# Deformable convolution inside a four-layer kernel: the first tile's images and offset terms are loaded before the offset stage's last stores, and the arena's buffers are placed anew

## The chip, the cores and the metric

The kernel runs on one core of one Trainium2 chip. The time is device time in microseconds (us) of one execution. The engines are TensorE (PE; its weight loads are shown as PEld), VectorE (DVE), ScalarE (ACT), GpSimd (POOL) and SyncE (SP). Here every transfer around the change is issued by SP, in program order, on one queue that 16 DMA engines serve.

## What is computed

The input x has 8 images of 32 channels and 128 by 128 pixels. Four layers follow each other, each as x = x + layer(norm(x)), where norm gives every channel of every image mean 0 and variance 1. The change concerns layer 1, the deformable convolution:

```python
off = conv2d(x, w_off, b_off, pad=1, dil=1)
off = jnp.clip(off, -1.0, 1.0)
...
samp = gather(y0, x0) * w00 + gather(y0, x0 + 1) * w01 + gather(y0 + 1, x0) * w10 + gather(y0 + 1, x0 + 1) * w11
out = jnp.einsum('bckhw,ock->bohw', samp, w_def.reshape(w_def.shape[0], C, K * K))
return out + b_def[None, :, None, None]
```

The offsets are clipped to -1 and 1, so each of the nine taps reads at most one pixel away from its place. Bilinear sampling then is a sum of the plain image and of differences of neighbouring rows and columns, each multiplied by the positive or the negative part of an offset, or by a product of two such parts.

## The kernel before

The eight images are worked on in two groups of four (`g`); a group's x stays in SBUF as 128 partitions, four images by 32 channels. The four layers run one after the other within a group, so what is described here happens twice per execution. The work buffers of all layers are cut out of one tile `arena`: each layer sets the cursor `cut` back to 0 and takes its buffers in order, so that a buffer of one stage lies on the bytes of another stage's buffers.

Layer 1 has two stages.

The **offset stage** goes over `N0` = 16 row tiles of eight rows. ACT writes normalised rows into `xq`, POOL forms the differences `D`, `E` and `F` (L801 to L806), and SP stores all of them as padded images in DRAM (`store_images`, L567). TensorE computes the offsets (L1157), and ACT and DVE clip them and split every value into three bf16 terms, series 0 for the offsets. For the products of two offsets TensorE swaps rows (`swap_offsets`, L1168), DVE multiplies (L1547, L1551), and a second series of three terms is made (L1533, L1538). SP stores the terms of series 0 to `offset_splits` and of series 1 to `product_splits` (`store_splits`, L577), and the positive and negative parts to `offset_halves` (`store_halves`, L584). In this loop SP's order is written out by hand: images two tiles ahead, then halves of tile i - 1, series 0 of tile i and series 1 of tile i - 1. After it SP stores the last row of two differences (L600) and waits until everything has landed.

A store of tile i goes to rows of DRAM that belong to four later row tiles and to one half of the rows: with `u = i % 2`, tiles 0 and 2 of the offset stage together hold what row tile 0 of the next stage needs for its images 0 and 1.

The **deformable stage** goes over the same 16 row tiles, and in each over units `b` = 0 to 3, one image each. A unit has six steps `t` of three products. TensorE spreads the bf16 terms over the partitions (`spread_coefs`, L1198) into a ring of three pairs of PSUM banks, and DVE multiplies two of the three products (L1603); POOL multiplies the third (L819) with coefficients that SP loads from `offset_halves` (`load_coefficients`, L627). The products lie in a ring `A` of eight buffers, the coefficients in a ring `cf` of six. TensorE sums products and the plain image with the weights (`sum_item`, L1224), in an order fixed ahead (`ITEMS`, `SUMMED`), a step or more behind the multiplications; at a unit's end ACT copies the sums out (L977). A unit's images come by nine loads (`load_images`, L615 and L619), the terms of two units by three loads (L639).

All engines wait on semaphores. `hold(engine, semaphore, value)` is a wait followed by an increment of a counter that nobody reads. In the deformable stage SP goes, for each unit, through: the terms (units 0 and 2 only), coefficient 0, the nine image loads, coefficients 1 to 5.

## Time and profile before

| | |
|---|---|
| median of 3 runs | 4081.46 us (4080.74 to 4097.63) |
| profiled execution | 4081.07 us, its span 4079.0 us |
| PE busy | 3535.1 us, 87% of the span |
| DVE busy | 3151.9 us, 77% |
| POOL busy | 2182.0 us, 53% |
| ACT busy | 677.7 us, 17% |

The span reaches from the first to the last instruction of the profiled execution; the time of that execution is 2.07 us longer. Busy shares are means over stages with different limits: what a stage waits for has to be read within the stage. The first group leaves the offset stage at about 400 us of the span, the second at about 2400 us.

### The profile page before, as it was taken

The page shows a single profiled execution, that of the slowest core. Times are in us where ns is not written, and L with a number is a line of the kernel's source. Part 1 is how long each engine was busy: PE and PEld are TensorE (multiplying, and loading weights), DVE is VectorE, ACT ScalarE, POOL GpSimd, SP SyncE. Part 2 cuts the span into 40 slices and gives each one's busy share as a digit, 9 for nine tenths or more (in the row PEclk, how much of TensorE's full clock was granted, in tenths as well). Part 3 has the DMA queues.
Part 4 walks back from the last instruction along what each step waited for, and adds up shares of the span by engine and source line. Part 5 has one row for each costly group of instructions (what it writes and reads, how often), then busy time and mean ns, then how long its engine had stood idle before and what let it go on. Part 6 is the DMA issues. An engine that isn't in the chain of part 4 may idle for free. (4 is left out here: it accounts for less than half of the span.)

```text
span 4079.0 us, 74104 instructions
## 1 busy us (share of the span) xinstructions
PE 3535.1 (87%) x24952; PEld 1089.9 (27%) x24952; DVE 3151.9 (77%) x3171; ACT 677.7 (17%) x747; POOL 2182.0 (53%) x1159
## 2 busy tenths in 40 slices
PE   4775899999999968996777749999999999599949
PEld 2232122222222223442222212222222222244423
DVE  5878788888888866777466868888888888477764
ACT  1365000000000021111424630000000000211114
POOL 3373677878777742220015627777877877322100
PEclk8987899999999989998888869999999999799979
DMA  5887999999999952000877869999999999401016
GB/s 162 210 315 262 299 318 312 309 317 316 310 316 311 320 180 62 24 24 0 231 218 217 327 240 315 312 308 306 314 318 315 313 308 314 148 24 30 6 41 184
DMA packets 294435, 933.69 MB, mean 229 GB/s; under 512 B 47323, under 2 KB 80163, under 8 KB 292259
## 3 DMA queue, kind: packets, MB, share of 16 engines
q1 hardware_dynamic: 293440, 931.38, 71.9%
q8 instruction: 88, 1.44, 0.1%
q10 hardware_dynamic: 864, 0.54, 0.0%
q14 instruction: 43, 0.33, 0.0%
HBM read 742.92 MB, written 153.41 MB: 220 GB/s over the span
## 5 line engine op out<-in xcount | busy, mean ns | idle before, releaser
L1603 DVE SCALAR_TENSOR_TENSOR arena<-ps,arena 128x1024 f32<-128x1024 f32 x1536 | 1789.8, 1216 | 284.4 <-PE ps L1198 221.6
L819 POOL TENSOR_TENSOR arena<-arena 128x1024 f32<-128x1024 f32 x768 | 1664.8, 2189 | 568.6 <-DMA arena<-padded_images 286.8
L1224 PE MATMUL ps<-arena,wq 128*32 128x512 f32 (+1 forms) x10752 | 1317.6, 601 | 0.0
L1198 PE MATMUL ps<-arena,sel 108*128 108x512 bf16 (+1 forms) x3072 | 840.5, 384 | 54.8 <-DMA arena<-product_splits 34.1
L1198 PEld LDWEIGHTS ps<-arena,sel 108*128 108x128 bf16 (+1 forms) x3072 | 205.5, 97 | 956.2 <-DVE arena L1603 562.4
L1224 PEld LDWEIGHTS ps<-arena,wq 128*32 128x32 f32 (+1 forms) x10752 | 272.1, 109 | 674.0 <-issue 621.6
L1269 PE MATMUL ps<-arena,conv1T 128*128 128x512 f32 x768 | 352.7, 621 | 106.0 <-POOL arena L474 83.4
L977 ACT ACTIVATE arena<-ps 128x512 f32<-128x512 f32 x128 | 76.6, 598 | 2070.0 <-PE ps L1224 2070.0
L1269 PE MATMUL ps<-arena,conv2T 128*128 128x512 f32 x768 | 334.8, 592 | 0.0
L469 POOL TENSOR_TENSOR arena<-arena 128x576 f32<-128x576 f32 x32 | 46.3, 1448 | 538.1 <-DVE arena L469 441.2
L1685 DVE TENSOR_TENSOR X<-ps,X 32x512 f32<-32x512 f32 x256 | 274.2, 1071 | 4.4
L785 POOL TENSOR_TENSOR X<-arena 128x1024 f32<-128x1024 f32 x32 | 77.7, 2428 | 322.4 <-DVE arena L1515 322.4
L1269 PEld LDWEIGHTS ps<-arena,conv1T 128*128 128x128 f32 x768 | 151.8, 200 | 306.2 <-issue 278.6
L1157 PE MATMUL ps<-arena,woffT 32*32 32x512 f32 x4608 | 187.2, 672 | 35.4 <-ACT arena L918 25.3
L1141 PE MATMUL ps<-arena,w0S 96*32 96x512 f32 x1536 | 181.5, 627 | 20.3 <-issue 18.2
L1269 PEld LDWEIGHTS ps<-arena,conv2T 128*128 128x128 f32 x768 | 145.9, 190 | 183.7 <-issue 183.7
L1168 PE MATMUL ps<-arena,swap 128*128 128x512 bf16 x192 | 71.5, 530 | 124.0 <-DVE arena L1538 124.0
L1324 DVE BATCH_NORM_STATS2 bnst<-X 128x6 f32<-128x512 f32 (+1 forms) x256 | 161.7, 678 | 15.9 <-DMA X<-in_x_dram 14.2
L1309 PE MATMUL ps<-arena,w3S 96*32 96x512 bf16 x2304 | 142.3, 392 | 34.5 <-DMA arena<-arena 30.5
L1710 DVE SCALAR_TENSOR_TENSOR arena<-arena,vec 128x1024 f32<-128x1024 f32 x32 | 41.1, 1283 | 153.5 <-ACT arena L1043 124.6
L801 POOL TENSOR_TENSOR arena<-arena 128x1188 f32<-128x1188 f32 x32 | 86.3, 2698 | 107.0 <-DMA padded_images<-arena 95.2
L1641 DVE TENSOR_TENSOR arena<-arena,ps 128x512 f32<-128x512 f32 x64 | 43.8, 684 | 106.8 <-PE ps L1269 104.0
(179 smaller groups left out, 2395.8 us busy)
## 6 DMA issues: line engine op xcount, KB each, us to landing
arena<-offset_halves SPq DMA_DIRECT2D x768, 512.0 KB, 7.4
arena<-padded_images SPq DMA_DIRECT2D x1024, 164.8 KB, 5.6
padded_images<-arena SPq DMA_DIRECT2D x128, 528.0 KB, 5.5
arena<-padded_images SPq DMA_DIRECT2D x128, 494.2 KB, 6.3
arena<-in_x_dram SPq DMA_DIRECT2D x88, 384.0 KB, 9.2
arena<-arena SPq DMA_DIRECT2D x64, 438.4 KB, 7.5
offset_splits<-arena SPq DMA_DIRECT2D x32, 768.0 KB, 4.0
arena<-corners SPq DMA_DIRECT2D x128, 148.5 KB, 2.9
```

What stands on the lines that cost most here:

```text
L785: po.tensor_tensor(X[:, PADR + i * R0:PADR + (i + 1) * R0, :], y[u], r[u], ALU.add).then_inc(x0_done, 1)
L801: po.tensor_tensor(E[u], flat[:, at + LW:at + LW + EROWS * LW], flat[:, at:at + EROWS * LW], ALU.subtract).then_inc(diff_step, 1)
L819: po.tensor_tensor(A[x % NA], cf[t % NCF], window(1 + kind, b, tap), ALU.mult)\
L1141: last = nc.tensor.matmul(rows(banks(2 * (i % 4) + h)[C * b:C * b + C]), w0S[0:3 * C, b, ky, :], stk0[i % NSTK][0:3 * C, b, at:at + R1, :] ...
L1157: last = nc.tensor.matmul(rows(banks(b)[C * j:C * j + C]), woffT[lo:lo + C, t, :], xq[x][lo:lo + C, a:a + 4, 1 + t % 3:1 + t % 3 + W], sta ...
L1198: last = nc.tensor.matmul(banks(2 * (n % RING) + h), sel[0:k_rows, tap, b % GP, :], st[kind][e][0:k_rows, PX1 * h:PX1 * h + PX1], start=Tr ...
L1224: last = nc.tensor.matmul(rows(banks(6 + b % 2))[C * q:C * q + C], weights, source, start=of_unit < 2, stop=of_unit >= NITEMS // GB - 2)
L1269: last = nc.tensor.matmul(banks(k).rearrange("p (h t) -> p h t", t=T2), weights[:, y, k, :], source[:, k, ds(y, R2) if conv == 0 else ds(R ...
L1309: nc.tensor.matmul(rows(banks(2 * h + n)[C * b:C * b + C]), w3S[0:3 * C, term, ky, :], sgnk[i % NSGN][b][0:3 * C, at + ky:at + ky + 4, 0:W ...
L1324: nc.vector.bn_stats(bnst[:, ds(c, 1), :].rearrange("p a b -> p (a b)"), X[:, ds(c * 4 + PADR, 4), :].rearrange("p h w -> p (h w)")).then_ ...
L1603: stt(out=A[x % NA], in0=rows(banks(2 * (n % RING), 2)), scalar=0.0, in1=window(1 + kind, b, tap), op0=ALU.max, op1=ALU.mult).then_inc(dve ...
L1685: last = nc.vector.tensor_tensor(dst, banks(4 + 2 * u + par)[C * k:C * k + C, :].rearrange("p (h t) -> p h t", t=T2), dst, ALU.add)
```

## The change

The loads of the deformable stage's first terms (units 0 and 1 of row tile 0) and of unit 0's nine images are put into SP's order at the top of the last full round of the offset stage's loop (i = 15), ahead of `store_halves(14)`, `store_splits(0, 15)`, `store_splits(1, 14)` and of the two stores of the last round. They wait for what they need alone: the images, with the last rows that are now stored just before, and the first two stores of terms. The six coefficients of unit 0 follow the last store, and the waits for all stores of terms come behind these. Row tile 0's other loads are written out instead of being the loop's first round.

In the arena `cf` moves from behind `A` to between its third and its fourth buffer. So `A[0]` to `A[2]` lie on differences, `cf` on a difference, `ofb` and `halves`, and `A[3]` to `A[7]` on `halves` and `terms`. The waits move with it: POOL and ACT wait for all stores of terms before their first work of the stage; DVE waits for the halves, for series 0 and for one of the two semaphores of series 1 at its third product (x = 3); TensorE starts to spread when series 0 is done and waits for series 1 at step 1.

```diff
--- before.py
+++ after.py
@@ -216,8 +216,10 @@
         cut[0] = 0
         img = [[take(IFLAT).rearrange("p (h w) -> p h w", w=LW) for _ in range(2)] for _ in range(3)]
         st = [[take(PX0 // 2).bitcast(bf16) for _ in range(GB // GP)] for _ in range(2)]
-        A = [take(R0, W) for _ in range(NA)]
+
+        A = [take(R0, W) for _ in range(3)]
         cf = [take(R0, W) for _ in range(NCF)]
+        A += [take(R0, W) for _ in range(3, NA)]
         accs = [take(PX1) for _ in range(GB)]
 
         cut[0] = 0
@@ -584,29 +586,6 @@
                     sy.dma_start(placed(dst, [[2 * GP * PX0, P // 2], [PX0, 2 * GP], [1, BANK]]),
                                  halves[u][0:P:2]).then_inc(halves_stored[u], 16)
 
-                store_images(0)
-                store_images(1)
-                for i in range(N0 + 1):
-                    if i + 2 < N0:
-                        store_images(i + 2)
-                    if i:
-                        store_halves(i - 1)
-                    if i < N0:
-                        store_splits(0, i)
-                    if i:
-                        store_splits(1, i - 1)
-                for k, tile in ((2, E[1]), (3, F[1])):
-                    n = LW if k == 2 else LW - 1
-                    sy.dma_start(img_d[k, :, (H + 1) * LW:(H + 1) * LW + n], tile[:, R0 * LW:R0 * LW + n])\
-                      .then_inc(last_rows_stored, 16)
-                hold(sy, last_rows_stored, 16 * 2 * (g + 1))
-                for u in range(2):
-                    hold(sy, imgs_stored[u], IMG0 * (1 + N0 // 2 * (g + 1)))
-                for u in range(2):
-                    hold(sy, halves_stored[u], HLV0 * (1 + N0 // 2 * (g + 1)))
-                    for k in range(2):
-                        hold(sy, stk_stored[k][u], STK0 * (1 + N0 // 2 * (g + 1)))
-
                 def load_images(i, c, b):
 
                     hold(sy, prod_summed, SUM0 + TILE_PRODS * c + UNIT_PRODS * (b - 1))
@@ -627,22 +606,60 @@
                     sy.dma_start(cf[n % NCF].rearrange("p h w -> p (h w)"),
                                  placed(src, [[0, C], [GP * PX0, PARTS], [1, PX0]])).then_inc(cf_loaded[n % NCF], 16)
 
-                with sy.Fori(0, N0) as i:
+                def load_splits(i, c, e):
+                    hold(sy, spread, TILE_VE * c + UNIT_VE * GP * (e + 1))
+                    for s, lo, many, step, src in ((0, 0, 6, 4, stk_d[e, ds(i, 1), 1, 0, 0, 0:PX0]),
+                                                   (0, VE_ROWS, 12, 2, stk_d[e, ds(i, 1), 0, 0, 0, 0:PX0]),
+                                                   (1, 0, 6, 1, stz_d[e, ds(i, 1), 0, 0, 0, 0:PX0])):
+                        sy.dma_start(st[s][e][lo:lo + 3 * GP * many],
+                                     placed(src, [[step * 3 * GP * PX0, many], [PX0, 3 * GP], [1, PX0]]))\
+                          .then_inc(stk_loaded[e], 16)
+
+                store_images(0)
+                store_images(1)
+                for i in range(N0 + 1):
+                    if i + 2 < N0:
+                        store_images(i + 2)
+                    if i == N0 - 1:
+                        for k, tile in ((2, E[1]), (3, F[1])):
+                            n = LW if k == 2 else LW - 1
+                            sy.dma_start(img_d[k, :, (H + 1) * LW:(H + 1) * LW + n], tile[:, R0 * LW:R0 * LW + n])\
+                              .then_inc(last_rows_stored, 16)
+                        hold(sy, last_rows_stored, 16 * 2 * (g + 1))
+                        for u in range(2):
+                            hold(sy, imgs_stored[u], IMG0 * (1 + N0 // 2 * (g + 1)))
+                        hold(sy, off_conv, 2 + N0 * (g + 1))
+                        for k in range(2):
+                            hold(sy, stk_stored[k][0], STK0 * (1 + N0 // 2 * g + 2))
+                        load_splits(0, g * N0, 0)
+                        load_images(0, g * N0, 0)
+                    if i:
+                        store_halves(i - 1)
+                    if i < N0:
+                        store_splits(0, i)
+                    if i:
+                        store_splits(1, i - 1)
+                for u in range(2):
+                    hold(sy, halves_stored[u], HLV0 * (1 + N0 // 2 * (g + 1)))
+                for s in range(STEPS):
+                    load_coefficients(0, g * N0, 0, s)
+                for u in range(2):
+                    for k in range(2):
+                        hold(sy, stk_stored[k][u], STK0 * (1 + N0 // 2 * (g + 1)))
+
+                def load_tile(i, begun=0):
                     c = g * N0 + i
-                    for b in range(GB):
+                    for b in range(begun, GB):
                         if b % GP == 0:
-                            e = b // GP
-                            hold(sy, spread, TILE_VE * c + UNIT_VE * GP * (e + 1))
-                            for s, lo, many, step, src in ((0, 0, 6, 4, stk_d[e, ds(i, 1), 1, 0, 0, 0:PX0]),
-                                                           (0, VE_ROWS, 12, 2, stk_d[e, ds(i, 1), 0, 0, 0, 0:PX0]),
-                                                           (1, 0, 6, 1, stz_d[e, ds(i, 1), 0, 0, 0, 0:PX0])):
-                                sy.dma_start(st[s][e][lo:lo + 3 * GP * many],
-                                             placed(src, [[step * 3 * GP * PX0, many], [PX0, 3 * GP], [1, PX0]]))\
-                                  .then_inc(stk_loaded[e], 16)
+                            load_splits(i, c, b // GP)
                         load_coefficients(i, c, b, 0)
                         load_images(i, c, b)
                         for s in range(1, STEPS):
                             load_coefficients(i, c, b, s)
+
+                load_tile(0, 1)
+                with sy.Fori(1, N0) as i:
+                    load_tile(i)
 
                 def store_corners(i):
                     u = i % 2
@@ -806,6 +823,9 @@
                         po.tensor_tensor(F[u][:, 0:EROWS * LW - 1], E[u][:, 1:EROWS * LW], E[u][:, 0:EROWS * LW - 1],
                                          ALU.subtract).then_inc(diffs_ready, 1)
 
+                for u in range(2):
+                    for k in range(2):
+                        hold(po, stk_stored[k][u], STK0 * (1 + N0 // 2 * (g + 1)))
                 with po.Fori(0, N0) as i:
                     c = g * N0 + i
                     for t in range(TILE_STEPS):
@@ -969,6 +989,9 @@
                 zmid()
 
 
+                for u in range(2):
+                    for k in range(2):
+                        hold(ac, stk_stored[k][u], STK0 * (1 + N0 // 2 * (g + 1)))
                 with ac.Fori(0, N0) as i:
                     c = g * N0 + i
                     for b in range(GB):
@@ -1183,7 +1206,8 @@
                 swap_offsets(N0 - 1, 1)
 
 
-                hold(pe, lo_ready[1], 1 + N0 * (g + 1))
+                hold(pe, off_biased, 2 + N0 * (g + 1))
+                hold(pe, lo_ready[0], 1 + N0 * (g + 1))
 
                 def spread_coefs(c, t, k, n):
 
@@ -1238,6 +1262,8 @@
                     c = g * N0 + i
                     n = 0
                     for t in range(TILE_STEPS):
+                        if first and t == 1:
+                            hold(pe, lo_ready[1], 1 + N0 * (g + 1))
                         for k, (who, _, _) in enumerate(step_products(t)):
                             if who == "ve":
                                 spread_coefs(c, t, k, n)
@@ -1596,6 +1622,11 @@
                             if who != "ve":
                                 continue
                             x = 3 * t + k
+                            if first and x == 3:
+                                for u in range(2):
+                                    hold(ve, halves_stored[u], HLV0 * (1 + N0 // 2 * (g + 1)))
+                                    hold(ve, stk_stored[0][u], STK0 * (1 + N0 // 2 * (g + 1)))
+                                hold(ve, stk_stored[1][0], STK0 * (1 + N0 // 2 * (g + 1)))
                             if n % UNIT_VE == 0:
                                 ve.wait_ge(img_loaded[b % 2], 16 * IMG_LOADS * (c * 2 + b // 2 + 1))
                             ve.wait_ge(spread, SPREAD0 + TILE_VE * c + n + 1)
```

SP at the end of the offset stage, before (`x8` and the like count equal rows that follow each other; 768x1x512 is a store of terms, 36x1x1024 a load of them):

```order
L584 DMA offset_halves<-arena 256x1x512 [waits halves_multiplied]
L577 DMA offset_splits<-arena 768x1x512 [waits lo_ready0]
L577 DMA product_splits<-arena 192x1x512 [waits lo_ready1]
L584 DMA offset_halves<-arena 256x1x512 [waits halves_multiplied]
L577 DMA product_splits<-arena 192x1x512 [waits lo_ready1]
L600 DMA padded_images<-arena 128x132
L600 DMA padded_images<-arena 128x131
L630 UNCONDITIONAL_BRANCH [waits last_rows_stored,imgs_stored0,imgs_stored1,halves_stored0,stk_stored00,stk_stored10,halves_stored1,stk_stored01,stk_stored11]
L630 ISA
L639 ISA [waits spread]
L639 DMA arena<-offset_splits 36x1x1024
```

And SP there with the change:

```order
L626 DMA padded_images<-arena 128x131
L614 DMA arena<-offset_splits 36x1x1024 [waits last_rows_stored,imgs_stored0,imgs_stored1,off_conv,stk_stored00,stk_stored10,spread]
L614 DMA arena<-offset_splits 72x1x1024
L614 DMA arena<-product_splits 36x1024
L594 DMA arena<-padded_images 96x1x1318 [waits prod_summed]
L598 DMA arena<-padded_images 32x1318 x8
L586 DMA offset_halves<-arena 256x1x512 [waits halves_multiplied]
L579 DMA offset_splits<-arena 768x1x512 [waits lo_ready0]
L579 DMA product_splits<-arena 192x1x512 [waits lo_ready1]
L586 DMA offset_halves<-arena 256x1x512 [waits halves_multiplied]
L579 DMA product_splits<-arena 192x1x512 [waits lo_ready1]
L606 DMA arena<-offset_halves 128x1x1024 [waits halves_stored0,halves_stored1,pool_prod]
```

Twelve loads moved ahead of five stores; they wait for stores of images and for the first stores of terms (`stk_stored00`, `stk_stored10`), no longer for the last ones. The first coefficient now stands right behind the last store and waits for the halves.

DVE at the start of the deformable stage, with the change (128x1024 is one product; before, the last three rows were one row, x11, with the waits of the first of them):

```order
L1577 TENSOR_TENSOR ps<-arena 128x1024 [waits halves_multiplied]
L1559 TENSOR_TENSOR ps<-ps,arena 128x1024 [waits hi_ready1]
L1564 TENSOR_TENSOR arena<-ps,arena 128x1024 [waits mid_ready1]
L1634 SCALAR_TENSOR_TENSOR arena<-ps,arena 128x1024 [waits prod_summed,spread,img_loaded0]
L1634 SCALAR_TENSOR_TENSOR arena<-ps,arena 128x1024 [waits prod_summed,spread]
L1634 SCALAR_TENSOR_TENSOR arena<-ps,arena 128x1024 [waits halves_stored0,stk_stored00,halves_stored1,stk_stored01,stk_stored10,prod_summed,spread]
L1634 SCALAR_TENSOR_TENSOR arena<-ps,arena 128x1024 [waits prod_summed,spread] x9
```

The instructions and their order are those of before; a wait for five semaphores of stores has been put in front of the third product.

## Rows read from the trace of the kernel before

**Rows 1.** The page: busy time, share of the span and instructions; costliest groups of instructions.

```profile
PE 3535.1 (87%) x24952; PEld 1089.9 (27%) x24952; DVE 3151.9 (77%) x3171; ACT 677.7 (17%) x747; POOL 2182.0 (53%) x1159
...
L819 POOL TENSOR_TENSOR arena<-arena 128x1024 f32<-128x1024 f32 x768 | 1664.8, 2189 | 568.6 <-DMA arena<-padded_images 286.8
```

**Rows 2.** Windows: us and busy us of each engine, granted clock, DMA share, GB/s.

```profile
410.00:420.00 10.00, 2.74 (x6) 0.73 (x6) 0.00 (x0) 0.00 (x0) 0.00 (x0) 0.50 0.39 121
...
500.00:550.00 50.00, 50.00 (x348) 11.75 (x344) 44.93 (x42) 1.79 (x3) 40.78 (x20) 1.00 1.02 318
```

**Rows 3.** Timeline, first passage: start us, us, engine, line, operation, [idle before <- what ended it].

```profile
406.87 1.23 DVE L1538 TENSOR_TENSOR arena<-ps,arena 128x1024 bf16<-128x1024 f32 x1 [1.09 <-ACT arena L939]
...
408.13 0.54 SPq L577 DMA_DIRECT2D product_splits<-arena  x1
...
408.71 1.09 SPq L600 DMA_DIRECT2D padded_images<-arena  x2
...
412.11 2.01 SPq L639 DMA_DIRECT2D arena<-offset_splits  x2
...
415.05 0.61 SPq L627 DMA_DIRECT2D arena<-offset_halves  x1
...
416.02 0.63 SPq L615 DMA_DIRECT2D arena<-padded_images  x1
...
416.87 5.59 SPq L619 DMA_DIRECT2D arena<-padded_images  x8
...
425.82 4.62 DVE L1603 SCALAR_TENSOR_TENSOR arena<-ps,arena 128x1024 f32<-128x1024 f32 x4 [17.73 <-DMA arena<-padded_images]
...
426.06 8.58 POOL L819 TENSOR_TENSOR arena<-arena 128x1024 f32<-128x1024 f32 x4 [67.35 <-DMA arena<-padded_images]
...
428.07 3.56 PE L1224 MATMUL ps<-arena,wq 96*32 96x512 f32 x16
...
428.92 0.20 PEld L1224 LDWEIGHTS ps<-arena,wq 128*32 128x32 f32 x4 [0.66 <-POOL arena L819]
...
429.51 0.61 SPq L615 DMA_DIRECT2D arena<-padded_images  x1
...
437.42 1.92 PE L1224 MATMUL ps<-arena,wq 128*32 128x512 f32 x16
...
443.00 8.63 POOL L819 TENSOR_TENSOR arena<-arena 128x1024 f32<-128x1024 f32 x4 [2.43 <-DMA arena<-padded_images]
```

**Rows 4.** Timeline, second group's passage.

```profile
2412.57 0.54 SPq L577 DMA_DIRECT2D product_splits<-arena  x1
...
2429.95 4.62 DVE L1603 SCALAR_TENSOR_TENSOR arena<-ps,arena 128x1024 f32<-128x1024 f32 x4 [17.41 <-DMA arena<-padded_images]
...
2433.05 0.20 PEld L1224 LDWEIGHTS ps<-arena,wq 128*32 128x32 f32 x4 [0.66 <-POOL arena L819]
```

**Rows 5.** Waits, 500 to 1480 us: total us, times, longest us.

```profile
ACT arena L977 <- PE ps L1224: 947.7, 60, 19.2
...
DVE arena L1603 <- DMA arena<-padded_images: 3.0, 4, 1.3
```

**Rows 6.** Timeline, stores in the offset stage's last rounds.

```profile
385.66 0.54 SPq L577 DMA_DIRECT2D product_splits<-arena  x1
...
391.05 0.53 SPq L584 DMA_DIRECT2D offset_halves<-arena  x1
```

**Rows 7.** Store L584 issued at 402.28: landing.

```profile
DMA to landing us min/median/max: 3.1/3.1/3.1
```

**Rows 8.** Load L627 issued at 415.05: landing.

```profile
DMA to landing us min/median/max: 4.7/4.7/4.7
```

**Rows 9.** Timeline, two rounds of swap matmuls in the second group.

```profile
2357.47 2.72 PE L1168 MATMUL ps<-arena,swap 128*128 128x512 bf16 x6 [5.76 <-DVE arena L1538]
...
2369.02 1.46 PE L1168 MATMUL ps<-arena,swap 128*128 128x512 bf16 x6 [1.88 <-DVE arena L1538]
```

**Rows 10.** Loads L627, 405 to 450 us: landing.

```profile
DMA to landing us min/median/max: 4.3/8.7/10.6
```

## The prediction

> **What bounds the kernel now.** I read the engines' shares first. TensorE is busy 87% of the span [rows 1], so a stretch in which it stands still is a place to look. The table of windows has one at each group's passage from the offset stage to the deformable stage: from 410 to 420 us TensorE is busy 2.74 of 10 us, DVE, ACT and POOL not at all, and the DMA engines at 0.39 of their time, while the running stage (500 to 550 us) has TensorE busy throughout [rows 2]. The timeline then shows what stands in that hole. DVE's last operation of the offset stage ends at 406.87 + 1.23 = 408.10 us. SP issues the last store at 408.13 and the last rows at 408.71, waits until all has landed, and only at 412.11 begins the loads: terms, coefficient 0 (415.05), images (416.02 to 416.87 + 5.59 = 422.46). The images land when DVE begins, at 425.82; POOL begins at 426.06, TensorE sums from 428.07 and takes POOL's first product at 428.92 [rows 3]. So DVE stands 17.7 us. The second group repeats it: the last store is issued at 2412.57, DVE waits 17.41 us and begins at 2429.95, and POOL's first product is taken at 2433.05 [rows 4].
>
> Whether an earlier start moves the stage's end is told by the waits of the running stage: ACT, which copies a unit's sums out, waits for TensorE 60 times and 947.7 us, while DVE waits for images 4 times and 3.0 us in all [rows 5]. TensorE sets the pace of this stage, so what TensorE gains at its start stays gained at its end, and the later layers follow in order.
>
> **What the change moves, first group.** No arithmetic is added or taken away; the terms of the sum are the loads and the waits.
>
> *Terms and images.* They now stand behind the store that SP issues at 385.66 [rows 6]. After its 0.54 us come the two stores of last rows (1.09 us of issue), their landing (from 408.71 + 1.09 = 409.80 to 412.11, so 2.31 us), the three loads of terms with what follows them (412.11 to 415.05, 2.94 us with a wait) and the images (416.02 to 422.46, 6.44 us) [rows 3]: 386.20 + 1.09 + 2.31 + 2.94 + 6.44 = 399.0 us for the last issue. From that to the landing it took 425.82 - 422.46 = 3.36 us before; 402.4 us is well ahead of DVE's 408.10. TensorE's first two spreads can follow the last swap at about 400 us. The images are therefore no longer what starts DVE: it goes on at about 408.15 with its first two products. The cover of these loads is the tail of the offset stage itself. If it were gone, the images would cost what they cost now.
>
> *Stores that are pushed back.* The halves of tile 14, issued at 391.05 before, now go out at about 399, and two stores of terms behind them by 400.1; the halves of tile 15 were due at 402.28 anyway and the last terms at 408.13, both issued then as before [rows 3, 6, 7]. Nothing in the offset stage waits for the stores of tiles 14 and 15, as a buffer is awaited two tiles later and there is no tile 16 or 17. I cost the push at nothing; what hides it is the 3.3 us between 399 and the halves of tile 15. If it showed, it would do so in what now waits for them: coefficient 0, DVE's third product and POOL.
>
> *Coefficient 0 and POOL.* This is what is late next. Coefficient 0 stands behind the last store: 408.13 + 0.54 and some 0.36 us of waits (the gap between 415.05 + 0.61 and 416.02) give 409.0 us for its issue [rows 3]. Its landing is known at two ends: a store of the same tensor and size landed in 3.1 us with little behind it [rows 7], the same load in 4.7 us with the images behind it [rows 8]. Now five more coefficients follow, so I take 4.5: POOL begins at 413.5 and, at 2189 ns for a product [rows 1], is done at 415.7. POOL's wait for the last store of terms ends before, as that store is issued 0.9 us ahead of the coefficient and is smaller.
>
> *TensorE.* It takes products in a fixed order. Plain image and DVE's first product are summed before 415.7, then it stands until POOL's first product, which it took at 428.92 before: 428.92 - 415.7 = **13.2 us** earlier. This is less than DVE's 17.7, as DVE can only fill a ring of eight and then waits for TensorE. POOL goes on at 2.19 us a product, quicker than TensorE uses them.
>
> *The clock.* The first 16 summing matmuls took 3.56 us, the same number 1.92 us at 437.42 [rows 3]: the lower level of 1.2 GHz against 2.4. Six swap matmuls of the second group took 1.46 us after TensorE had stood 1.88 us, and 2.72 after 5.76 [rows 9]. With the change TensorE works from 408 to about 412, stands some 3.7 us and goes on, which lies between these rows. So the first group of sums may save 1.64 us, or the next group may pay 1.64 us once more; I take neither. The Trainium skill, "TensorE: Matmul & The Clock Gate", Part 1, says that the throttled clock is the default, that sustained work releases it and that idling brings it back. It speaks against counting the early work as a warm-up; by it the sum would be 1.64 us less for each group, 22.8 in place of 26.1 us.
>
> *Unit 1.* Its images were issued at 429.51, 0.6 us after TensorE took POOL's first product, and POOL still waited 2.43 us for them [rows 3]. With the change their turn comes behind seven coefficients, at about 416.7, 12.8 us earlier, against 13.2 for the need. The 0.4 us lie in the slack that TensorE's lag behind the two multipliers gives, which hid the 2.43 us too.
>
> *Second group.* The last store at 2412.57 gives 2413.5 for coefficient 0, 2418.0 for its landing, 2420.2 for POOL's product, against 2433.05 [rows 4]: **12.9 us**.
>
> *Placement and holds.* Other addresses and some ten more waits per group, each on something landed or long due, I cost at nothing.
>
> The sum is 13.2 + 12.9 = 26.1 us. Against the profiled execution's own 4081.07 us (a span of 4079.0 and 2.07 around it) this is 4055.0; the median of the runs stands 0.39 us above that execution, so **4055 us**, 0.64% less. The bounds for each group: 1.4 us more with the landing of 3.1; 4.2 less with the median landing of a coefficient in the full stream, 8.7 [rows 10]; the clock, 1.64 either way. Together 7.1 to 16.2 a group.
>
> **The rivals.**
> *The whole hole closes.* If coefficients land as fast as they are issued and TensorE stays at its higher clock, a group gains 15.5 to 17.5 us and the time is 4046 to 4050. For it: the DMA queue is nearly empty at 408. Against it: the 2.19 us of POOL's first product cannot be taken away, and its coefficient cannot be loaded before the halves' buffer is free.
>
> *Half is given back by the queue.* The prefetched loads stand in front of the last stores, and the first coefficients wait for these and then crowd each other. If the halves of tile 15 land 10.6 us after 402.28, the longest landing of a coefficient in the busy stream [rows 7, 10], coefficient 0 goes out 3.9 us later than above; with unit 1's images late by a similar amount a group gains 6 to 10 us: 4061 to 4069. The Trainium skill, "DMA: Bandwidth & Descriptors", section "Queues, rings and completion order", says that descriptors are taken in ring order, which speaks for this rival; the time above hangs on the rows alone. Against it: the loads' issue (6.44 us) is slower than the queue empties, as they land 3.36 us after the last issue.
>
> *It doesn't start earlier.* If the loads' waits are met as late as before, by the stores or by the stage's own credits, or if TensorE's start hangs on something not seen here, the time stays within some 12 us of 4081. Against it: the last of their waits that has a row, that for the last rows, ends at 389.6 by the steps above.
>
> *Slower.* The new places of `A` and `cf` could make products or sums slower through the memory that they share. The stage has 384 steps a group, 768 in all; with 26.1 us gained, 34 ns more in each step is the break-even, and 60 ns more gives 4081 + 20 = 4101 us. It decides from 34 ns on, which is 1.5% of the two DVE products of a step, and no row shows products of one kind that differ by their buffer: DVE's first four products, into four different buffers, took 4.62 us [rows 3]. I hold it unlikely.
>
> **How the numbers follow.** The forecast (a gain of 22 to 30 us, 4051 to 4059) gets 0.55, the whole hole 0.12, half given back 0.18, no earlier start 0.11, slower 0.04. A half per cent, which is about what a measurement of this kernel tells from no change, is 20.4 us: below 4061 us. The first two cases and a third of the third's lower edge lie there: 0.55 + 0.12 + 0.06 = 0.73 for faster, 0.04 for slower, and 0.23 between. From 4047 to 4064 the range holds the forecast, most of the whole hole and two thirds of the half, about 0.78.
>
> **What would show it.** In the changed profile, DVE's first product should begin within 0.2 us of the end of its last operation of the offset stage; the loads of images should be issued from about 392 to 399 us; POOL should begin at about 413.5 and TensorE take its product at about 415.7, and ACT's copies should keep the present pace. The forecast is wrong if DVE still waits for images, if POOL starts after 416, if TensorE's summing slips behind between the first and the second unit, or if the steps of the running stage have become longer.

## The result, and the profile after

| | before | with the change |
|---|---|---|
| median of 5 runs, same rounds | 4095.49 us (4080.74 to 4098.02) | 4059.43 us (4054.78 to 4074.67) |
| profiled execution, its span | 4081.07 us, 4079.0 us | 4054.78 us, 4052.9 us |
| D to the first copy of a unit, first and second group | 38.34 and 37.76 us | 25.87 and 26.28 us |
| D to the last copy of the stage | 1068.24 and 1074.58 us | 1055.53 and 1057.51 us |

The ratio is 0.993, its 95% interval 0.9906 to 0.9954. D stands here and below for the end of DVE's last operation in the offset stage (first group 408.10 us before, 411.92 + 1.22 = 413.14 with the change; second group 2412.55 and 2403.47). Times in a passage are told from there, as D itself came up to 9 us earlier or later from one execution of a kernel to the next. The predicted 4055 us is 4 us below the measured 4059.43, which lies in the range; but the difference of the two medians, 36.1 us, is more than the range allowed for (4081.46 - 4047 = 34.5). That the two times lie so near each other is in part luck: the level of the kernel before came out 14.0 us above the 4081.46 that was counted from, and the gain 9.6 us above the forecast 4081.46 - 4055 = 26.5.

The timeline of the changed kernel, first passage and then second (start us, us, engine, line, operation, idle before and what ended it; SPq are SP's issues; a line "..." stands for rows left out, here and in the code below):

```profile
398.27 5.04 SPq L598 DMA_DIRECT2D arena<-padded_images  x8
...
403.43 0.61 SPq L586 DMA_DIRECT2D offset_halves<-arena  x1
...
411.92 1.22 DVE L1564 TENSOR_TENSOR arena<-ps,arena 128x1024 bf16<-128x1024 f32 x1 [1.09 <-ACT arena L959]
...
413.06 4.60 DVE L1634 SCALAR_TENSOR_TENSOR arena<-ps,arena 128x1024 f32<-128x1024 f32 x4
...
413.96 6.88 SPq L606 DMA_DIRECT2D arena<-offset_halves  x7
...
417.87 8.58 POOL L839 TENSOR_TENSOR arena<-arena 128x1024 f32<-128x1024 f32 x4 [54.12 <-DMA arena<-offset_halves]
...
420.26 0.20 PEld L1248 LDWEIGHTS ps<-arena,wq 128*32 128x32 f32 x8 [4.78 <-POOL arena L839]
...
436.00 6.88 DVE L1634 SCALAR_TENSOR_TENSOR arena<-ps,arena 128x1024 f32<-128x1024 f32 x6 [2.58 <-DMA arena<-padded_images]
...
436.20 12.90 POOL L839 TENSOR_TENSOR arena<-arena 128x1024 f32<-128x1024 f32 x6 [4.50 <-DMA arena<-padded_images]
...
437.28 0.60 PE L1222 MATMUL ps<-arena,sel 36*128 36x512 bf16 x2 [1.36 <-DVE arena L1634]
...
439.01 0.60 ACT L1000 ACTIVATE arena<-ps 128x512 f32<-128x512 f32 x1 [27.13 <-PE ps L1248]
...
2402.24 1.23 DVE L1564 TENSOR_TENSOR arena<-ps,arena 128x1024 bf16<-128x1024 f32 x1 [1.09 <-ACT arena L959]
...
2408.98 8.56 POOL L839 TENSOR_TENSOR arena<-arena 128x1024 f32<-128x1024 f32 x4 [56.18 <-DMA arena<-offset_halves]
...
2411.37 1.94 PE L1248 MATMUL ps<-arena,wq 128*32 128x512 f32 x8 [3.83 <-POOL arena L839]
...
2429.75 0.60 ACT L1000 ACTIVATE arena<-ps 128x512 f32<-128x512 f32 x1 [27.55 <-PE ps L1248]
```

The images are all issued at 403.31, well before D, and DVE goes from its last split straight to its first product: the wait of 17.73 us [rows 3] is gone. POOL now begins 4.73 us after D, where it began 17.96 us after it, and what ends its wait has changed from the images to its own coefficient. TensorE takes POOL's first product at D + 7.12 (D + 7.90 in the second group); before, at D + 20.82 and D + 20.50 [rows 3, 4]. Its matmuls stand 3.04 us for it in the first group (4.78 from weight load to weight load, the row shown) and 3.83 in the second. POOL's wait for unit 1's images, 2.43 us before [rows 3], is 4.50 us here; DVE now waits for them too, 2.58 us, and this stops TensorE for 1.36 us.

The same copies of the kernel before, from its timeline, and then waits of the running stage with the change, 500 to 1480 us (total us, times, longest us):

```profile
446.44 0.60 ACT L977 ACTIVATE arena<-ps 128x512 f32<-128x512 f32 x1 [39.60 <-PE ps L1224]
...
2450.31 0.60 ACT L977 ACTIVATE arena<-ps 128x512 f32<-128x512 f32 x1 [39.02 <-PE ps L1224]
```

```profile
ACT arena L1000 <- PE ps L1248: 947.5, 60, 18.9
...
DVE arena L1634 <- DMA arena<-padded_images: 1.4, 1, 1.4
```

ACT's wait for TensorE was 947.7 us in this stretch [rows 5]: the running stage is as it was, TensorE still sets its pace, and a row tile takes 65.62 us in both kernels. What is gained lies at the start.

**Where the 26.1 us between the two spans lie.** D of the first group came 5.04 us later, which is within what D differs by between executions of one kernel; the first group's stage is 12.71 us shorter, the stretch from there to D of the second group 1.41 us, the second group's stage 17.07 us; what follows is 0.07 us longer. Of the 17.07 us some 5.6 lie in later row tiles: four are longer in this execution of before (66.48, 70.17, 67.04 and 66.17 us in place of 65.62), two in this one of the change (66.72 and 66.31). Such tiles come in other executions of both kernels too, so two traces are not enough, and more were taken.

### The profile page after: what moved, and what is told of

It reads as the page before. It is cut to its first block and busy times, and to the rows that moved or that the text cites. A ratio compares the mean times of both kernels' runs of the same rounds, so it can differ in the third digit from the quotient of the medians.

```text
span 4052.9 us, 73784 instructions
## 1 busy us (share of the span) xinstructions
PE 3532.7 (87%) x24924; PEld 1090.7 (27%) x24952; DVE 3154.8 (78%) x3171; ACT 677.7 (17%) x747; POOL 2180.5 (54%) x1159
## 5 line engine op out<-in xcount | busy, mean ns | idle before, releaser
L1222 PE MATMUL ps<-arena,sel 108*128 108x512 bf16 (+1 forms) x3072 | 841.0, 384 | 17.1 <-DVE arena L1564 13.9
L1191 PE MATMUL ps<-arena,swap 128*128 128x512 bf16 x164 | 65.6, 555 | 133.8 <-DVE arena L1564 133.5
L1350 DVE BATCH_NORM_STATS2 bnst<-X 128x6 f32<-128x512 f32 (+1 forms) x256 | 161.7, 679 | 16.2 <-DMA X<-in_x_dram 14.4
```

Of the source, the lines that this page charges most:

```text
L1191: last = nc.tensor.matmul(banks(6 + h), swap[:, :], split[0][t][u][:, BANK * h:BANK * h + BANK], start=t == 0, stop=t == 2)
L1222: last = nc.tensor.matmul(banks(2 * (n % RING) + h), sel[0:k_rows, tap, b % GP, :], st[kind][e][0:k_rows, PX1 * h:PX1 * h + PX1], start=Tr ...
L1350: nc.vector.bn_stats(bnst[:, ds(c, 1), :].rearrange("p a b -> p (a b)"), X[:, ds(c * 4 + PADR, 4), :].rearrange("p h w -> p (h w)")).then_ ...
```

## The experiments

**What two kernels differ by, and by how much.** Theory: the gain lies between D and the first unit's copy. Rival: part of it lies in later row tiles of the stage. The changed kernel once more, once more again, and the kernel before twice, all with a profile.

> The changed kernel unaltered, in five rounds beside the kernel before, to see how its times spread. Measured from the end of DVE's last operation of the offset stage (D), ACT's copy of the first unit began at D + 38.3 and D + 37.8 us before and at D + 25.9 and D + 26.3 with the change. Theory (the change gains what the first unit gains, 12.5 + 11.5 us): a ratio to the kernel before of 0.994, and the same two distances within 0.5 us. Rival (the 36 us between the two medians are the change's): a ratio of 0.991 or lower, and a gain elsewhere in the trace.

> The kernel before, unaltered, for a second trace. The deformable stage took 1068.2 and 1074.6 us from D to the last copy before, 1055.5 and 1057.5 with the change and 1060.9 and 1061.6 in its second trace; what lies around the two stages differs by some 5 us between traces of one kernel. Theory (the change gains 12 us a group at the first unit, and the other 12 us of the 36 between the medians are the spread of either kernel): first unit at D + 37.5 to D + 38.5 again, the stage at 1068 to 1073 us in both groups, the rest of the span within 8 us of the first trace's. Rival (the change also shortens the later row tiles): row tiles of the kernel before again 5 us longer in sum in the second group.

> The same once more: first unit at D + 37.5 to D + 38.5; by the theory the two groups' stages are 1068 to 1073 us, by the rival the second group's is 1074 or more again.

> The changed kernel once more, on the same chip as the two of the kernel before: first unit at D + 25.5 to D + 26.5, stages of 1055 to 1062 us, by the theory 24 us less in the two stages together than the kernel before on this chip, by the rival over 28.

The repeated change took 4062.62 us, 0.9926 [0.9909, 0.9943] of before in its rounds; the three single runs 4082.64, 4075.8 and 4058.78. The ratio lies between the theory's 0.994 and the rival's 0.991, so the passages have to decide. Over three traces of each kernel:

| mean of six passages | before | change | gained by a group |
|---|---|---|---|
| TensorE takes POOL's first product | D + 20.71 | D + 7.39 | 13.3 |
| first unit's copy | D + 38.15 | D + 25.93 | 12.2 |
| last copy of the stage | D + 1070.66 | D + 1058.54 | 12.1 |

The gain is complete at the first unit and in the mean neither grows nor shrinks over the 63 units behind it: in these traces the rival falls. The tiles that are longer than 65.62 us add 3.1 us to a stage before and 3.2 us with the change. Twice 12.1 to 12.2 is 24.2 to 24.4 us, 0.994 of before, inside both intervals. The ratios themselves, 0.993 and 0.9926, stand for some 29 and 30 us; the runs of all rounds, 38 of the kernel before and 11 of the change, have means of 4088.0 and 4061.2 us, 26.8 apart. If whole executions gain a few us more than the passages, no trace here shows where.

Between the first two lines of the table 1.1 us are lost. From POOL's first product to the copy TensorE took 17.1 to 17.6 us before, 18.3 to 18.8 with the change.

**Placement.** The old places of `A` and `cf`, with the waits that these need. If the new places cost something in each step, this is faster than the change; if they are what lets POOL start early, it is slower.

```diff
-        A = [take(R0, W) for _ in range(3)]
+        A = [take(R0, W) for _ in range(NA)]
         cf = [take(R0, W) for _ in range(NCF)]
-        A += [take(R0, W) for _ in range(3, NA)]
...
+                for k, u in ((0, 0), (0, 1), (1, 0)):
+                    hold(sy, stk_stored[k][u], STK0 * (1 + N0 // 2 * (g + 1)))
                 for s in range(STEPS):
                     load_coefficients(0, g * N0, 0, s)
```

> The moved loads with the arena's buffers in their old places (cf behind all of A); the six first coefficients then also wait for the stores of terms whose buffers they overwrite. Theory (the order gives the gain; with the order alone those stores land before the first coefficient's turn): first unit at D + 26 in both groups, within 1 us of the changed kernel, and the ratio to the kernel before within 0.002 of the changed kernel's. Rival (the placement is what lets the coefficients go early): coefficient 0 two to four us later, first unit at D + 28 to D + 30, 4 to 8 us slower than the changed kernel.

It took 4149.14 us, 1.0133 [1.0111, 1.0155]: a miss for both. Its first units came at D + 26.2 and 26.47, its first group's stage took 1060.8 us, but the second group's 1146.07. That cannot be placement, which is the same in both groups. The edit also put three waits more into SP's program, so two kernels followed: the same with three waits taken out behind the coefficients, so that SP's count is that of the change, and the change itself with three increments of a counter that nobody reads, which is the edit shown.

```diff
                 load_tile(0, 1)
+                for _ in range(3):
+                    sy.sem_inc(phases_begun, 1)
                 with sy.Fori(1, N0) as i:
```

> The moved loads with the arena's old places again, now with as many instructions on SP as the changed kernel has (three of the last four waits for stores of terms stand ahead of the coefficients, one behind). Theory (placement costs nothing here; what made the first try slow was the length of SP's program): first unit at D + 26 and a ratio to the kernel before within 0.002 of the changed kernel's 0.993. Rival (the placement decides): first unit at D + 28 or later and 4 us or more slower, or row tiles above 70 us as in the first try.

> The changed kernel with three increments of the unread counter more per group in SP's program, in front of its loop over row tiles 1 to 15; nothing else. In the two kernels that came out some 80 us slower, the second group's row tiles took 71 to 74 us each in place of 65.6, SP stood 8.5 us at the start of each round and queue 14, of instructions, moved 112 packets in place of 42; both have three instructions more per group on SP ahead of that loop. Theory (where SP's loop lies among its instructions decides whether its code is fetched anew in each round): this kernel does the same, row tiles of 71 to 74 us in the second group, 112 packets on queue 14, ratio to the kernel before 1.013. Rival (what those two kernels did to buffers and orders is the cause): the changed kernel's 0.993 and 42 packets.

The old places with an equal count took 4054.41 us, 0.9932 [0.9912, 0.9952], first units at D + 25.82 and 26.51: within these intervals, 0.002 to either side, the placement neither costs nor gives. The three increments took 4140.78 us, 1.0135 [1.011, 1.0161], and again only the second group's stage is longer, 1142.71 us. Its SP timeline around two starts of a round of the loop:

```profile
2733.63 6.47 SPq L606 DMA_DIRECT2D arena<-offset_halves  x5
...
2748.19 1.97 SPq L614 DMA_DIRECT2D arena<-offset_splits  x2
...
2771.70 7.12 SPq L606 DMA_DIRECT2D arena<-offset_halves  x5
...
2779.51 1.93 SPq L614 DMA_DIRECT2D arena<-offset_splits  x2
```

The last coefficients of a round are issued at 2733.63 + 6.47 = 2740.10, the next round's first terms only at 2748.19: SP stands 8.1 us. Within the round, ahead of unit 2's terms, the same step takes 0.7 us (2778.82 to 2779.51). At all fourteen later starts of a round SP stands 7.4 to 9.1 us here, and at most 0.82 us with the change. The queue of instructions shows what happens there, first in this kernel's page, then in that of the change (packets, MB, share):

```profile
q14 instruction: 112, 0.92, 0.1%
```

```profile
q14 instruction: 42, 0.34, 0.0%
```

Four of the 112 packets move between 2740 and 2749 us, while SP stands; with the change this queue moves none from 2550 to 2760 us. Code is fetched in every round of the second group's loop, and the loads of the round's first unit come late.

**What the images are worth.** The images go back behind coefficient 0, everything else stays early.

```diff
                         load_splits(0, g * N0, 0)
-                        load_images(0, g * N0, 0)
...
-                for s in range(STEPS):
+                load_coefficients(0, g * N0, 0, 0)
+                load_images(0, g * N0, 0)
+                for s in range(1, STEPS):
```

> The changed kernel, but unit 0's nine image loads stand behind the last store and coefficient 0, as before; the terms stay early and the last rows too. Theory (images are half of the hole, the wait for the last store's landing and the terms' issue the other half): the images are issued from D + 1.5 to D + 8 and land at D + 11, DVE and POOL begin then, first unit at D + 32: 6 us a group slower than the changed kernel, 12 us in all, ratio to the kernel before 0.997. Rival 1 (coefficient 0 is the only gate, the images' place does not count): first unit at D + 26, no difference. Rival 2 (the images alone made the hole): first unit at D + 37, 0.999 to 1.000.

It took 4073.57 us, 0.9953 [0.9937, 0.9968]. From its timeline:

```profile
416.18 5.05 SPq L598 DMA_DIRECT2D arena<-padded_images  x8
...
426.30 4.62 DVE L1635 SCALAR_TENSOR_TENSOR arena<-ps,arena 128x1024 f32<-128x1024 f32 x4 [12.33 <-DMA arena<-padded_images]
```

DVE waits 12.33 us for the images again (11.19 in the second group); first units come at D + 33.57 and 31.38, mean 32.5. Of the 12.2 us, 6.5 belong to the images ahead of the last stores. The other 38.15 - 32.5 = 5.7 are the remainder; they are put down to what no longer stands between D and the first coefficient, the landing of the last stores and the terms, which no run moved by itself.

**Unit 1's images, or the clock?** For the 1.1 us that are lost, unit 1's images are put ahead of the very last store, so that nobody waits for them.

```diff
+                    if i == N0:
+                        load_images(0, g * N0, 1)
                     if i:
                         store_splits(1, i - 1)
...
-                        load_images(i, c, b)
+                        if not begun or b > begun:
+                            load_images(i, c, b)
```

> The changed kernel with unit 1's nine image loads ahead of the last store instead of behind seven coefficients; as many instructions on SP. In the changed kernel's first group DVE waited 2.58 us and POOL 4.50 us for these images and TensorE stood 1.36 us. Theory (unit 1's images behind the coefficients cost the changed kernel 1 to 1.5 us a group): no wait of DVE for them, first unit at D + 24.5 to D + 25, 2 to 3 us in all, ratio to the kernel before about 0.992. Rival 1 (the ring of products covers the wait): first unit unchanged at D + 26. Rival 2 (these 1.8 MB ahead push coefficient 0 back): POOL begins 2 to 5 us later than D + 4.7 and D + 5.5, first unit at D + 28 or later.

No wait for unit 1's images is left, and the kernel is no faster for it: 4066.3 us, 0.9951 [0.9931, 0.997]. The images now stand ahead of the last store and the coefficients, so POOL begins at D + 8.42 and 8.08 in place of some 5, TensorE takes its product at D + 10.81 and 10.47, and first units come at D + 29.36 and 29.01, as the second rival said. From taking to copy it is still 18.55 and 18.54 us, with no wait for images in it. So what is lost there is something else, and the windows point to TensorE's clock (us; busy us and instructions of PE, PEld, DVE, ACT, POOL; granted clock, DMA share, GB/s), in this kernel after 422.48, in the second passage of the change after 2411.37, and in the kernel before after 428.92:

```profile
424.00:426.00 2.00, 2.00 (x8) 0.43 (x4) 0.58 (x1) 0.00 (x0) 2.00 (x2) 0.50 0.83 277
426.00:428.00 2.00, 2.00 (x9) 0.20 (x8) 1.78 (x2) 0.00 (x0) 2.00 (x2) 0.50 0.92 365
428.00:432.00 4.00, 4.00 (x28) 0.98 (x24) 2.67 (x3) 0.00 (x0) 2.34 (x2) 0.97 0.84 335
```

```profile
2413.00:2415.00 2.00, 2.00 (x8) 0.43 (x4) 0.69 (x1) 0.00 (x0) 2.00 (x2) 0.50 1.03 277
2415.00:2417.00 2.00, 2.00 (x10) 0.32 (x10) 1.66 (x2) 0.00 (x0) 2.00 (x2) 0.58 1.00 246
2417.00:2421.00 4.00, 4.00 (x28) 1.00 (x30) 2.94 (x3) 0.00 (x0) 2.49 (x2) 1.00 1.03 308
```

```profile
431.00:433.00 2.00, 2.00 (x16) 0.47 (x12) 0.80 (x1) 0.00 (x0) 2.00 (x2) 0.90 1.07 225
```

TensorE goes on at 0.50, the lower level of 1.2 GHz, until about 428 in the first, until almost 2417 in the second, each over 5 us after POOL's first product; before, it was at 0.90 already in the window that begins 2.1 us after it, as TensorE had begun to sum 0.85 us ahead of the product and did not stand again. Rows of the second passage of the change show the price, the first two at the lower level, the others of the same shapes at the higher:

```profile
2413.24 1.89 PE L1222 MATMUL ps<-arena,sel 108*128 108x512 bf16 x4
2415.06 1.85 PE L1248 MATMUL ps<-arena,wq 128*32 128x512 f32 x8
...
2419.77 1.04 PE L1222 MATMUL ps<-arena,sel 108*128 108x512 bf16 x4
...
2426.49 1.06 PE L1248 MATMUL ps<-arena,wq 128*32 128x512 f32 x8
```

With the first eight sums, 1.94 us at 2411.37, that is 0.88 + 0.85 + 0.79 = 2.5 us more than at the higher level; the first 16 sums of the kernel before paid 3.56 - 1.92 = 1.64 [rows 3]. The difference, 0.9 us, is an estimate of what the clock cost here, and near the 1.1 that are lost.

Windows of one microsecond say the same of five of the change's six passages: the clock is at 1.00 from D + 13 or 14 on, 5 to 7 us after the product was taken, and TensorE does not stand at all until the copy. In the sixth, the one shown above, it is at 1.00 from D + 11 on, and there the 1.36 us for unit 1's images are lost instead. The first passage of the old places with the equal count is of this second kind: 1.00 from D + 11 on, and TensorE stands 1.18 us for the images. So the two take turns: where the clock comes back sooner, TensorE reaches the wait for the images. This is read from the passages; no run has neither.

**Coefficients earlier.** Coefficients 0 and 1 need only the halves of tiles 0 and 2. Three kernels issue them before D; they differ in where unit 1's images and the other four coefficients stand, and POOL's waits for the terms move behind its first product.

> The changed kernel with coefficients 0 and 1 loaded right behind the early images (their buffers lie on offsets that are clipped by then), coefficients 2 to 5 ahead of the last store, POOL free to begin its first product without the last stores, and unit 1's images ahead of the wait for the last stores. Theory (with the change, coefficient 0 and POOL's first product are the gate, then unit 1's images behind seven coefficients): POOL's first product ends before D, TensorE takes it at about D + 3 in place of D + 7.1 and D + 7.9 without standing still, DVE waits no more for unit 1's images, first unit at D + 20 to D + 21.5: 4 to 6 us a group, 8 to 12 us in all, ratio to the kernel before about 0.991. Rival (TensorE's clock and order set the first unit, not the coefficient): POOL begins early but first unit at D + 24 or later, 4 us in all or less. Other rival (the coefficients ahead push the last store back and hold DVE or ACT): no gain.

> Unit 1's images ahead of the last store and coefficients 0 and 1 behind the third of the pushed-back stores, POOL free for its first product as in the first try with early coefficients; as many instructions on SP as the changed kernel. Theory (after the change, POOL's first product and unit 1's images set the first unit): TensorE takes POOL's first product at about D + 3 without standing, first unit at D + 21 to D + 22, 4 to 5 us a group, 8 to 10 us in all, ratio to the kernel before about 0.9905. Rival (the queue is full by then, and what is moved ahead pushes the halves' last store and coefficients 2 to 5 back): DVE waits for the halves at its third product, POOL for coefficient 2, first unit at D + 24 or later, no more than 4 us in all.

The first (coefficients 2 to 5 ahead of the last store, unit 1's images right behind it) has three SP instructions more for each group, as two kernels above: 4143.62 us, 1.0132 [1.0112, 1.0152], so its time says nothing of the coefficients. Its first units came at D + 27.71 and 23.68. The second (unit 1's images ahead of the last store, SP's count kept) took 4050.88 us, 0.9917 [0.9899, 0.9936]. POOL starts at D, but then stands for coefficient 2, behind the images:

```profile
426.35 4.30 POOL L852 TENSOR_TENSOR arena<-arena 128x1024 f32<-128x1024 f32 x2 [5.30 <-DMA arena<-offset_halves]
```

Its first units, at D + 27.38 and 26.13, are no earlier than those of the change, as its rival said; its whole time is lower, with an interval that overlaps the change's. The third leaves unit 1's images where the change has them, keeps SP's count, and loads coefficients 2 and 3 as soon as the even tiles' halves have landed:

```diff
+                    if i == N0:
+                        hold(sy, halves_stored[0], HLV0 * (1 + N0 // 2 * (g + 1)))
+                        for s in range(2, 4):
+                            load_coefficients(0, g * N0, 0, s, False)
                     if i:
                         store_splits(1, i - 1)
...
+                    if i == N0 - 1:
+                        hold(sy, off_clipped, N0 * (g + 1))
+                        hold(sy, halves_stored[0], HLV0 * (1 + N0 // 2 * g + 2))
+                        for s in range(2):
+                            load_coefficients(0, g * N0, 0, s, False)
...
```

> Coefficients 0 and 1 behind the pushed-back stores, 2 and 3 behind the halves of tile 15 (their buffers lie on the halves of tile 14), 4 and 5 behind the last store, then unit 1's images; POOL free for its first product and no longer waiting for the halves; as many instructions on SP as the changed kernel. With both pulled ahead before, POOL waited 5.3 and 5.6 us for coefficient 2 at D + 11, behind unit 1's images. Theory (the queue's volume is now the bound, and what comes first in need has to come first): no wait for coefficients, TensorE from D + 3 on without standing, first unit at D + 22.5 to D + 24, a wait of 2 to 5 us for unit 1's images, 2 to 3 us a group, ratio to the kernel before about 0.992. Rival (the pushed-back stores cost as much as the coefficients gain): DVE's third product waits 3 us or more for the halves, first unit at D + 25 or later, ratio 0.993 or above.

```profile
411.63 1.23 DVE L1579 TENSOR_TENSOR arena<-ps,arena 128x1024 bf16<-128x1024 f32 x1 [1.09 <-ACT arena L974]
...
413.49 8.61 POOL L850 TENSOR_TENSOR arena<-arena 128x1024 f32<-128x1024 f32 x4 [51.21 <-issue]
...
416.93 2.36 DVE L1649 SCALAR_TENSOR_TENSOR arena<-ps,arena 128x1024 f32<-128x1024 f32 x2 [1.81 <-DMA offset_halves<-arena]
...
431.83 4.62 DVE L1649 SCALAR_TENSOR_TENSOR arena<-ps,arena 128x1024 f32<-128x1024 f32 x4 [2.11 <-DMA arena<-padded_images]
...
434.84 0.60 ACT L1015 ACTIVATE arena<-ps 128x512 f32<-128x512 f32 x1 [23.25 <-PE ps L1263]
```

Its timeline (D = 412.86) has POOL at D + 0.63, waiting for no load; TensorE takes its product at D + 3.03, and first units come at D + 21.98 and 21.89, 4.0 us a group before the change's mean. It took 4048.45 us, 0.991 [0.9892, 0.9929], the lowest of all kernels here; by whole times the intervals of the two overlap, and it is the passages that tell them apart. DVE now waits 1.81 us for the halves' store at its third product: there, what the change had pushed back is no longer hidden.

## Why the prediction came out as it did

- **Bound: right.** TensorE sets the stage's pace; what it gained at the start, 12.2 us, was still gained 63 units later, 12.1.
- **Images: right.** The last issue was foreseen 9.1 us before D and came 9.8 before; DVE starts at D with no wait.
- **Stores pushed back: right.** Halves of tile 14 went out 9.7 us before D, and DVE's third product waited for none of them.
- **Coefficient 0: right.** Foreseen at D + 0.9 with POOL at D + 5.4; measured D + 0.82 and 0.81, POOL D + 4.73 and 5.51. TensorE was to take the product 13.2 and 12.9 us earlier, and over three traces it was 13.3. The rivals of a whole hole, of half given back and of no earlier start fall with this and with the 12.2 us a group that were gained, and *slower by placement* with the old places, 0.9932 against 0.993.
- **The clock: mis-sized.** "I take neither" put nothing on it. Five passages of six paid about 1 us, within the bound of 1.64. Without a term for the clock the sum was 26.1 us; 24.2 to 24.4 were measured. In these five the clock was at 0.50 for 5 to 7 us after the product was taken, so TensorE's early work, broken off by a stand of 3 to 4 us, did not count as a warm-up. The Trainium skill, "TensorE: Matmul & The Clock Gate", Part 1, says that sustained work releases the throttled clock and that idling brings it back. The five passages agree with it; in the sixth the clock was back some 4 us after the product. By this rule the prediction's estimate was 22.8 us, and what was measured lies about halfway.
- **Unit 1's images: mis-sized.** "The 0.4 us lie in the slack" holds in five passages of six, where DVE waited up to 1 us and TensorE never stood, and fails in one, where DVE waited 2.58 us and TensorE stood 1.36.
- **The level of the kernel before: the step that failed.** "The median of the runs stands 0.39 us above that execution" took 4081.46, the middle of three runs, for the level of the kernel before. In the four sets of rounds its medians were 4095.49, 4093.3, 4083.42 and 4088.05 us, single runs 4077.7 to 4101.3. The two terms that were mis-sized made the gain smaller than forecast, by some 2 us; the level made the difference of the medians larger, 36.1 us, more than the range had room for. The range had bounds for each term of the sum and none for this one, although the three runs shown differ by 17 us. With more runs the difference falls: 26.8 us between the means of all rounds, 23.2 between the means of the three traced executions of each kernel, 24.2 to 24.4 by the passages. What makes other runs of the kernel before 5 to 15 us longer is in no trace, and stays open. A long execution need not be long in the passages: the trace with coefficients 0 and 1 and unit 1's images both early is of a run of 4063.95 us, 13 us above its kernel's median; there D came at 415.34, and 942.55 us lie between the first group's last copy and the second D, both the most of all traces (407.79 to 414.26 and 930.26 to 941.39 in the others).
- **Bounds and chances: added up wrongly.** 7.1 to 16.2 us a group are 4049 to 4067 us, and not 4047 to 4064. A third of the half-given-back case was counted below 4061 us, and two thirds of it below 4064, although it was put at 4061 to 4069.

## What to carry to other kernels

Where one stage's first loads stand behind another's last stores in one queue, split them by what each really needs: here the images gave 6.5 us and the rest of the passage 5.7, and the next thing in line, the first coefficients, was worth 4.0 more. A load put further forward delays what stands behind it: unit 1's images ahead of the last store removed that wait and cost 3.3. Tell the gain from the passage itself and from several traces, and give the level of the reference, not only the difference, bounds of its own: the same kernel before had medians from 4083.42 to 4095.49 us.

## What the runs showed of the hardware

Three instructions more on SP ahead of its loop in each group, of which the three increments do nothing, cost some 85 us: the second group's stage took 1142.71 us in place of 1057.51. By the edit the loop then lies three instructions further on in SP's program in the first group, and six in the second. In the second group every round but the first begins with a stop of 7.4 to 9.6 us in the three kernels that have the three more, the instruction queue moves 112 or 113 packets over the kernel in place of 42, and row tiles take 69 to 74 us in place of 65.6. In the first group nothing changes. Three kernels show it with three different edits, and the one with the old places and the old count does not. Which property of the place decides was not tried and stays open; here an edit that has no cost of its own changed the time by 2%.
